# Clamping both variances at zero on VectorE instead of ScalarE, in two residual convolutions with group norms

## The chip, the cores and the metric

One core of one Trainium2 chip runs the kernel. The metric is the device time of one execution in microseconds (us); less is better.

## The reference

The input x is 32 x 384 x 56 x 56, float32. Two layers follow each other, each x + conv(group norm(x)), with 32 groups of 12 channels:

```python
def _gn(v, G=32, eps=1e-5):
    g = v.reshape(B_, G, C_ // G, H_, W_)
    m = jnp.mean(g, axis=(2, 3, 4), keepdims=True)
    s = jnp.var(g, axis=(2, 3, 4), keepdims=True)
    return ((g - m) / jnp.sqrt(s + eps)).reshape(v.shape)

x = x + _L0_conv_ref(_gn(x), L0_conv_pe, L0_conv_weight, L0_conv_bias)
x = x + _L1_conv_ref(_gn(x), L1_conv_k)
```

Layer 0 adds pe (one value for each channel and row), convolves each channel circularly along H with 56 taps, and adds a bias. Layer 1 is a 3x3 convolution of each channel. Each variance is formed as the mean of the squares minus the square of the mean, so rounding could make it negative: hence a clamp at zero ahead of the root.

## The kernel before, in words

**Tiles.** A unit u is one group of 12 channels for 16 of the 32 images; there are 64. Image rows lie on partitions, even and odd columns in the two halves of the 128 partitions. A unit is 5.4 MB in one of 6 buffers X; the normalised unit goes to one of 3 buffers XN. A convolution of a channel is a set of matmuls of 64-partition pieces with band matrices W0 or W1.

**Phases and slots.** All engines walk the same list of phases v, each with 12 slots i, one for each channel. In phase v TensorE convolves unit v by layer 0, one channel a slot (line 415). Layer 1 lags by 30 slots, so in slot 6 of phase v it begins unit v-2 (line 382, centre; 390 and 398, neighbours), where it waits for the whole XN of that unit from GpSimd and ScalarE. In slot 3 it sums the statistics of layer 0 for unit v+1 over the partitions, in slot 9 those of layer 1 for unit v-1.

**VectorE**, in program order: in even slots it adds a pair of layer 1's channels from PSUM to X (line 331, which waits for line 398), in two of three slots layer 0's (line 322). In slot 3 it takes 3 of 9 image statistics of unit v+2 (bn_stats, line 273, at the first of which it waits for that unit's load), then variance(0, v+1): PSQ (line 290) and, behind a wait for its own semaphore, VAR[0] (line 293). In slot 4, behind the adds, scale(0, v+1) takes the reciprocal of STD (line 304). variance(1, v-1) is VAR[1] (line 296) in slot 9, and scale(1, v-1) is in slot 10 behind that slot's two adds. When v is odd it also sums a new W0 in slot 7 (line 284). For the first two units of layer 0 it normalises 5 of the 16 images itself (line 311).

**ScalarE** takes the squares of all 16 images in layer 1 (line 532) and squares and sums of 7 images in layer 0 (lines 528, 529); between them stand mean (lines 551, 554: copies the mean and squares it from PSUM) and deviation (lines 558, 560: clamps VAR, takes its root into STD). It normalises 2 images a unit (line 567).

**GpSimd** computes SHIFT (line 640) as soon as SCALE is there, then normalises 14 of 16 images (line 644), alternating between layer 0 and layer 1 of a phase.

**SyncE** issues all loads and stores of X in six parts a unit: a part is reloaded behind its store, which waits for line 331; W0, W1, the constant rows and GAIN go on the same queue.

Of the kernel before, what the change touches and what calls it, by code (L numbers as in the profile page):

```python
# [35 lines left out]
EARLY_SPLIT = {(0, 0): (6, 11), (0, 1): (6, 11)}  # L36
ACT_NORM = NB - 11
ADDS = 8

ONE = H  # L40
OUT = H + 1
# [5 lines left out]
ALU = mybir.AluOpType  # L47
ACT = mybir.ActivationFunctionType
# [7 lines left out]
def residual_convs(nc, x_h, w0_h, w1_h, marks_h, out_h):  # L56
    with ExitStack() as ctx:
        def sb(name, shape, dtype=F32):
            return ctx.enter_context(nc.sbuf_tensor(name, shape, dtype))
# [4 lines left out]
        def sem(name):  # L64
            return ctx.enter_context(nc.semaphore(name))
# [11 lines left out]
        VAR = [sb(f"VAR{l}", [128, NB]) for l in range(2)]  # L77
# [34 lines left out]
        var_ready = [sem(f"var{l}_ready") for l in range(2)]  # L112
        var_clamped = [sem(f"var{l}_clamped") for l in range(2)]
# [61 lines left out]
        def _(sp):  # L175
# [35 lines left out]
            def move_gain(u):  # L211
                sp.wait_ge(x1_done, ADDS * (u + 1))
                if u >= 1:
                    sp.wait_ge(gain_summed, u)
                sp.dma_start(GAIN[:].rearrange("c b v -> c (b v)"),
                             X[u % NX][ONE:SIDE + ONE + 1:SIDE].rearrange("p c b v -> p c (b v)")).then_inc(gain_moved, 16)
# [43 lines left out]
        def _(dve):  # L260
# [26 lines left out]
            def variance(l, u):  # L287
                dve.wait_ge(msq_ready[l], u + 1)
                if l == 0:
                    nc.vector.scalar_tensor_tensor(out=PSQ[:], in0=total0[:, :, 2], scalar=-1.0 / HALF, in1=MSQ[0][:],  # L290
                                                   op0=ALU.mult, op1=ALU.subtract).then_inc(part_ready, 1)
                    dve.wait_ge(part_ready, u + 1)
                    nc.vector.scalar_tensor_tensor(out=VAR[0][:], in0=total0[:, :, 0], scalar=-1.0 / HALF, in1=PSQ[:],
                                                   op0=ALU.mult, op1=ALU.add).then_inc(var_ready[0], 1)
                else:
                    nc.vector.scalar_tensor_tensor(out=VAR[1][:], in0=total1[:, :, 0], scalar=-1.0 / HALF, in1=MSQ[1][:],
                                                   op0=ALU.mult, op1=ALU.subtract).then_inc(var_ready[1], 1)

            def scale(l, u):
                dve.wait_ge(std_ready[l], u + 1)  # L300
                if u >= 2:
                    dve.wait_ge(xn_pool[l], u - 1)
                    dve.wait_ge(xn_act[l], u - 1)
                nc.vector.reciprocal(SCALE[l][u % 2][:], STD[l][:]).then_inc(scale_ready[l], 1)  # L304
# [34 lines left out]
            for v in PHASES:  # L339
                for i in range(CG):  # L340
                    n = CG * v + i
                    if i % 2 == 0:
                        add_conv1((n - LAG) // 2 - 1)
                    if i % 3 > 0 and exists(v):
                        add_conv0(n)
                    if i == 0 and exists(v + 1):
                        statistics(v + 1, 3)
                    if i == 5 and exists(v - 1):
                        sum_gain(v - 1)
                    if i == (7 if v > 0 else 1) and rows_group(v - 1) is not None:  # L350
                        sum_w0(rows_group(v - 1))
                    if i == 3 and exists(v + 2):
                        statistics(v + 2, 0)
                    if i == 3 and exists(v + 1):
                        variance(0, v + 1)
                    if i == 4 and exists(v + 1):
                        scale(0, v + 1)
                        normalise_early(0, v + 1)
                    if i == 6 and exists(v + 2):
                        statistics(v + 2, 1)  # L360
                    if i == 8 and exists(v + 2):
                        statistics(v + 2, 2)
                    if i == 9 and exists(v - 1):
                        variance(1, v - 1)
                    if i == 10 and exists(v - 1):
                        scale(1, v - 1)
                        normalise_early(1, v - 1)
# [137 lines left out]
        def _(act):  # L505
# [8 lines left out]
            def statistics(l, u, images):  # L514
                for b in images:
                    images_read[0] += 1
                    if b == 0:
                        if l == 0:
                            act.wait_ge(x_loaded[u % NX], 16 * PARTS * (u // NX + 1))
                        else:  # L520
                            act.wait_ge(x1_done, ADDS * (u + 1))
                        if u >= 2:
# [31 lines left out]
                nc.scalar.activation(MSQ[l][:], means[l], ACT.Square).then_inc(msq_ready[l], 1)  # L554

            def deviation(l, u):
                act.wait_ge(var_ready[l], u + 1)
                nc.scalar.activation(VAR[l][:], VAR[l][:], ACT.Relu).then_inc(var_clamped[l], 1)
                act.wait_ge(var_clamped[l], u + 1)
                nc.scalar.activation(STD[l][:], VAR[l][:], ACT.Sqrt, bias=TINY).then_inc(std_ready[l], 1)  # L560

# [30 lines left out]
            for v in PHASES:  # L592
# [4 lines left out]
                if v < EARLY and exists(v + 1):  # L597
                    squares(v + 1)
                    mean(0, v + 1)
                    deviation(0, v + 1)  # L600
                    normalise(0, v + 1)
# [10 lines left out]
                if v >= EARLY and exists(v + 1):  # L612
                    deviation(0, v + 1)
                if exists(v - 1):
                    statistics(1, v - 1, range(12, 16))
                if v < EARLY and exists(v - 1):
                    mean(1, v - 1)
                    deviation(1, v - 1)
# [92 lines left out]
```

## Time and profile before

| | |
|---|---|
| median of 3 runs | 1315.28 us (1314.0 to 1315.46) |
| profiled execution, own time | 1313.22 us |
| its span, first to last instruction | 1311.4 us |
| busy: TensorE matmul | 1267.1 us, 97% |
| busy: VectorE | 1141.7 us, 87% |
| busy: ScalarE | 1142.6 us, 87% |
| busy: GpSimd | 1102.3 us, 84% |
| mean granted TensorE clock | 0.995 of 2.4 GHz |
| DMA | 402.67 MB, 307 GB/s |

The durations below come from the profiled execution; an effect is added to its own time or, what is the same, to the median with the difference of 2.1 us kept. Matmuls are pipelined and overlap, so TensorE's busy share doesn't say that it is never waiting.

### The profile page before, as it was taken

What the parts mean: (1) busy time and instruction counts of PE and PEld (TensorE: products, weight loads), DVE (VectorE), ACT (ScalarE), POOL (GpSimd) and SP (SyncE); (2) the same over time, 40 slices, a digit from 0 to 9 for tenths busy, and PEclk for the clock granted to TensorE, in tenths of its full rate; (3) what the DMA queues carried; (4) which work ended last, traced back from release to release, by engine and by line L of the source; (5) the groups of instructions that cost most, each with busy time, mean ns of one, the idle gap of its engine ahead of it and who ended that gap; (6) DMA issues with size and microseconds to landing.
All of it is one profiled execution on the core that took longest, in us unless ns stands there. A gap on an engine that the chain in (4) does not pass through costs nothing.

```text
span 1311.4 us, 41868 instructions
## 1 busy us (share of the span) xinstructions
PE 1267.1 (97%) x14848; PEld 723.0 (55%) x14848; DVE 1141.7 (87%) x1921; ACT 1142.6 (87%) x4644; POOL 1102.3 (84%) x1910
## 2 busy tenths in 40 slices
PE   3699999999999999999999999999999999999998
PEld 1255555555555555555555555555555555555655
DVE  6778999988899899899988889999988998988853
ACT  4679999999999999999999999999999999999740
POOL 1588988988988999898898998989989899988942
PEclk9899999999999999999999999999999999999999
DMA  9469999999999999999999999999999999998433
GB/s 373 149 226 329 324 314 330 323 332 330 328 318 316 330 331 328 332 328 312 331 324 323 328 332 317 323 329 321 331 332 329 317 325 331 327 329 304 178 149 149
DMA packets 123361, 402.67 MB, mean 307 GB/s; under 512 B 15120, under 2 KB 16656, under 8 KB 123152
## 3 DMA queue, kind: packets, MB, share of 16 engines
q1 hardware_dynamic: 123104, 399.99, 87.4%
q8 instruction: 118, 1.93, 0.6%
q14 instruction: 91, 0.75, 0.2%
q10 hardware_dynamic: 48, 0.01, 0.0%
HBM read 220.85 MB, written 176.16 MB: 303 GB/s over the span
## 4 chain that ended last, share of the span: by engine, by line
PE 92%; POOL 3%; DMA 2%; DVE 1%; issue 1%; SPq 0%; ACT 0%; DVEq 0%; POOLq 0%; ACTq 0%
PE conv L390 26%; PE conv L415 22%; PE conv L382 21%; PE conv L398 20%; POOL XN L644 3%; DMA X<-x 2%; PE sums L472 1%; DVE X L322 1%; PE sums L439 1%; PE sums L450 0%; SPq L178 0%; PE sums L432 0%; DVE ST L273 0%; PE sums L455 0%; PE sums L447 0%
## 5 line engine op out<-in xcount | busy, mean ns | idle before, releaser
L644 POOL TENSOR_SCALAR XN<-X,NEG,SCALE 128x336 f32<-128x336 f32 x1776 | 1078.1, 626 | 22.7 <-PE conv L398 22.3
L390 PE MATMUL conv<-XN,W 64*56 64x448 f32 x3072 | 741.9, 541 | 0.1
L415 PE MATMUL conv<-XN,W 64*57 64x448 f32 x3072 | 722.8, 543 | 11.5 <-POOL XN L644 6.2
L382 PE MATMUL conv<-XN,W 64*56 64x448 f32 x3072 | 720.2, 541 | 3.4 <-POOL XN L644 2.8
L398 PE MATMUL conv<-XN,W 64*56 64x432 f32 x3072 | 714.8, 527 | 0.0
L331 DVE TENSOR_TENSOR X<-conv,X 128x896 f32<-128x896 f32 x384 | 415.1, 1081 | 105.2 <-PE conv L398 101.2
L532 ACT ACTIVATE SKIP<-X 128x336 bf16<-128x336 f32 x1024 | 478.1, 471 | 0.0
L322 DVE TENSOR_TENSOR X<-conv,X 128x896 f32<-128x896 f32 (+1 forms) x512 | 424.0, 829 | 8.0 <-PE conv L415 8.0
L415 PEld LDWEIGHTS conv<-XN,W 64*57 64x57 f32 x3072 | 202.4, 128 | 157.9 <-issue 116.0
L273 DVE BATCH_NORM_STATS2 ST<-X 128x6 f32<-128x336 f32 x593 | 264.4, 490 | 26.9 <-DMA X<-x 26.8
L398 PEld LDWEIGHTS conv<-XN,W 64*56 64x56 f32 x3072 | 234.8, 127 | 92.3 <-issue 50.9
L390 PEld LDWEIGHTS conv<-XN,W 64*56 64x56 f32 x3072 | 219.3, 126 | 95.1 <-PE conv L382 27.6
L382 PEld LDWEIGHTS conv<-XN,W 64*56 64x56 f32 x3072 | 196.1, 126 | 94.1 <-issue 57.2
L528 ACT ACTIVATE SKIP<-X 128x336 bf16<-128x336 f32 x431 | 201.6, 468 | 4.8 <-DMA X<-x 4.8
L529 ACT ACTIVATE SKIP<-X 128x336 bf16<-128x336 f32 x431 | 201.6, 468 | 0.0
L532 ACT ACTIVATION_READ_ACCUMULATOR SKIP<-X 128x1 f32 x1024 | 194.9, 190 | 0.0
L567 ACT ACTIVATE XN<-X,SHIFT,SCALE 128x336 f32<-128x336 f32 x262 | 160.0, 660 | 24.4 <-POOL SHIFT L640 21.6
L640 POOL TENSOR_TENSOR SHIFT<-NEG,SCALE 128x2 f32<-128x2 f32 (+1 forms) x128 | 25.4, 198 | 160.7 <-DVE SCALE L304 150.4
L551 ACT ACTIVATE NEG<-sums 128x16 f32<-128x16 f32 x128 | 23.6, 184 | 82.4 <-PE sums L455 49.1
L529 ACT ACTIVATION_READ_ACCUMULATOR SKIP<-X 128x1 f32 x431 | 80.7, 187 | 0.0
L528 ACT ACTIVATION_READ_ACCUMULATOR SKIP<-X 128x1 f32 x431 | 80.7, 187 | 0.0
L472 PEld LDWEIGHTS sums<-W 64*58 64x58 f32 x768 | 33.0, 132 | 27.0 <-issue 24.7
(40 smaller groups left out, 549.3 us busy)
## 6 DMA issues: line engine op xcount, KB each, us to landing
X<-x SPq DMA_DIRECT2D x384, 448.0 KB, 5.4
out<-X SPq DMA_DIRECT2D x384, 448.0 KB, 4.3
W<-w SPq DMA_DIRECT2D x32, 1008.0 KB, 8.7
W<-w SPq DMA_DIRECT2D x32, 354.0 KB, 6.7
GAIN<-X SPq DMA_DIRECT2D x64, 42.0 KB
W<-ROWS SPq DMA_DIRECT2D x124, 1.3 KB
W<-ROWS ACTq DMA_DIRECT2D x4, 1.3 KB
MARKS<-marks SPq DMA_DIRECT2D x1, 57.5 KB, 1.9
```

Source lines behind the costliest of these rows:

```text
L273: last = nc.vector.bn_stats(ST0[u % 2][:, b].rearrange("p a s -> p (a s)"), X[u % NX][:, :, b, :])
L322: nc.vector.tensor_tensor(x, conv0[:, n % 3 + 1 - channels:n % 3 + 1, 0:N], x, ALU.add).then_inc(x1_done, 1)
L331: nc.vector.tensor_tensor(x, conv1[pair % 2][:, :, 0:N], x, ALU.add).then_inc(x2_done, 1)
L382: nc.tensor.matmul(conv1[q // 2 % 2][LIVE[s], q % 2, 0:N], W1[u // 2 % 2][PART[s], c, 1, :], normalised(1, u)[PART[s], c].rearrange("p b v ...
L390: nc.tensor.matmul(conv1[q // 2 % 2][LIVE[s], q % 2, 0:N], W1[u // 2 % 2][PART[1 - s], c, 2 - 2 * s, :], normalised(1, u)[PART[1 - s], c]. ...
L398: nc.tensor.matmul(bank[:, :, 1 - s:V - s], W1[u // 2 % 2][PART[1 - s], c, 2 * s, :], normalised(1, u)[PART[1 - s], c, :, s:V - 1 + s], st ...
L415: nc.tensor.matmul(conv0[WIDE[s], n % 3, 0:N], W0[u // 2 % 2][PART[s], c, 1:OUT + 1], normalised(0, u)[PART[s], c].rearrange("p b v -> p ( ...
L528: nc.scalar.activation(skip(), x, ACT.Square, accum_out=st[:, b, 0, 0:1])
L529: nc.scalar.activation(skip(), x, ACT.Copy, scale=1.0 / HALF, accum_out=st[:, b, 0, 1:2]).then_inc(act_images, 1)
L532: nc.scalar.activation(skip(), x, ACT.Square, accum_out=ST1[u % 2][:, b:b + 1]).then_inc(act_images, 1)
L567: last = nc.scalar.activation(normalised(l, u)[:, :, b, :], X[u % NX][:, :, b, :], ACT.Identity, bias=SHIFT[l][u % 2][:, at:at + 1], scale ...
L644: last = nc.gpsimd.tensor_scalar(normalised(l, u)[:, :, b, :], X[u % NX][:, :, b, :], negative_mean(l, u)[:, b:b + 1], SCALE[l][u % 2][:, ...
```

## The change

`CLAMPED` names both layers. For these, VectorE computes max(VAR, 0) in place right behind the variance, after a wait for its own `var_ready`, and raises `var_clamped`; ScalarE waits for that before the root and no longer applies Relu. `var_ready` is raised by the unclamped variance as before, and TensorE's waits on it are unchanged.

```diff
--- before.py
+++ after.py
@@ -36,6 +36,7 @@
 EARLY_SPLIT = {(0, 0): (6, 11), (0, 1): (6, 11)}
 ACT_NORM = NB - 11
 ADDS = 8
+CLAMPED = (0, 1)
 
 ONE = H
 OUT = H + 1
@@ -292,9 +293,17 @@
                     dve.wait_ge(part_ready, u + 1)
                     nc.vector.scalar_tensor_tensor(out=VAR[0][:], in0=total0[:, :, 0], scalar=-1.0 / HALF, in1=PSQ[:],
                                                    op0=ALU.mult, op1=ALU.add).then_inc(var_ready[0], 1)
+                    if 0 in CLAMPED:
+                        clamp(0, u)
                 else:
                     nc.vector.scalar_tensor_tensor(out=VAR[1][:], in0=total1[:, :, 0], scalar=-1.0 / HALF, in1=MSQ[1][:],
                                                    op0=ALU.mult, op1=ALU.subtract).then_inc(var_ready[1], 1)
+                    if 1 in CLAMPED:
+                        clamp(1, u)
+
+            def clamp(l, u):
+                dve.wait_ge(var_ready[l], u + 1)
+                nc.vector.tensor_scalar(VAR[l][:], VAR[l][:], 0.0, None, ALU.max).then_inc(var_clamped[l], 1)
 
             def scale(l, u):
                 dve.wait_ge(std_ready[l], u + 1)
@@ -554,8 +563,9 @@
                 nc.scalar.activation(MSQ[l][:], means[l], ACT.Square).then_inc(msq_ready[l], 1)
 
             def deviation(l, u):
-                act.wait_ge(var_ready[l], u + 1)
-                nc.scalar.activation(VAR[l][:], VAR[l][:], ACT.Relu).then_inc(var_clamped[l], 1)
+                if l not in CLAMPED:
+                    act.wait_ge(var_ready[l], u + 1)
+                    nc.scalar.activation(VAR[l][:], VAR[l][:], ACT.Relu).then_inc(var_clamped[l], 1)
                 act.wait_ge(var_clamped[l], u + 1)
                 nc.scalar.activation(STD[l][:], VAR[l][:], ACT.Sqrt, bias=TINY).then_inc(std_ready[l], 1)
```

## Rows read from the trace of the kernel before

PE is TensorE, PEld its weight loads, DVE VectorE, ACT ScalarE, POOL GpSimd, SPq the queue of SyncE.

**Rows 1.** Waits of the whole run: total us, times, longest us.

```profile
POOL SHIFT L640 <- DVE SCALE L304: 150.4, 121, 19.2
...
DVE X L331 <- PE conv L398: 101.2, 122, 2.0
...
DVE ST L273 <- DMA X<-x: 26.8, 28, 6.5
...
PEld conv L382 <- POOL XN L644: 15.4, 39, 3.2
...
POOL SHIFT L640 <- PE conv L398: 10.2, 6, 2.3
...
DVE SCALE L304 <- ACT STD L560: 1.5, 2, 0.9
```

**Rows 2.** Timeline of VectorE, slots 9 and 10 of an even phase: start, us.

```profile
619.83 0.14 DVE L296 SCALAR_TENSOR_TENSOR VAR<-sums,MSQ 128x16 f32<-128x16 f32 x1
620.68 1.09 DVE L331 TENSOR_TENSOR X<-conv,X 128x896 f32<-128x896 f32 x1 [0.71 <-PE conv L398]
...
622.69 0.24 DVE L304 RECIPROCAL SCALE<-STD 128x16 f32<-128x16 f32 x1
```

**Rows 3.** Timeline of GpSimd: layer 1's XN in two successive phases.

```profile
623.25 8.49 POOL L644 TENSOR_SCALAR XN<-X,NEG,SCALE 128x336 f32<-128x336 f32 x14
...
642.51 8.49 POOL L644 TENSOR_SCALAR XN<-X,NEG,SCALE 128x336 f32<-128x336 f32 x14
```

**Rows 4.** Timeline of TensorE's weight loads: slot 6 of two successive phases.

```profile
631.80 0.18 PEld L382 LDWEIGHTS conv<-XN,W 64*56 64x56 f32 x4
...
651.06 0.13 PEld L382 LDWEIGHTS conv<-XN,W 64*56 64x56 f32 x2 [0.24 <-POOL XN L644]
```

**Rows 5.** Timeline of VectorE, slots 3 to 10 of an odd phase.

```profile
629.33 0.15 DVE L290 SCALAR_TENSOR_TENSOR PSQ<-sums,MSQ 128x16 f32<-128x16 f32 x1
629.52 0.17 DVE L293 SCALAR_TENSOR_TENSOR VAR<-sums,PSQ 128x16 f32<-128x16 f32 x1
630.37 1.09 DVE L331 TENSOR_TENSOR X<-conv,X 128x896 f32<-128x896 f32 x1 [0.68 <-PE conv L398]
...
639.89 0.14 DVE L296 SCALAR_TENSOR_TENSOR VAR<-sums,MSQ 128x16 f32<-128x16 f32 x1
639.97 1.07 DVE L331 TENSOR_TENSOR X<-conv,X 128x896 f32<-128x896 f32 x1
```

**Rows 6.** Waits between 130 and 1240 us: total us, times, longest us.

```profile
ACT VAR L558 <- DVE VAR L296: 7.4, 28, 0.4
PEld sums L430 <- ACT SKIP L532: 6.2, 29, 0.2
```

**Rows 7.** Groups by line: count, busy us, mean ns, idle before.

```profile
L558 ACT ACTIVATE VAR<-VAR 128x16 f32<-128x16 f32 x128 | 26.6, 208 | 10.4 <-DVE VAR L296 8.1 <-DVE VAR L293 2.1
```

**Rows 8.** Timeline of VectorE in an odd phase with a late x load.

```profile
591.25 0.51 DVE L273 BATCH_NORM_STATS2 ST<-X 128x6 f32<-128x336 f32 x1 [1.13 <-DMA X<-x]
...
591.87 0.17 DVE L293 SCALAR_TENSOR_TENSOR VAR<-sums,PSQ 128x16 f32<-128x16 f32 x1
591.96 1.08 DVE L331 TENSOR_TENSOR X<-conv,X 128x896 f32<-128x896 f32 x1
...
601.47 0.15 DVE L296 SCALAR_TENSOR_TENSOR VAR<-sums,MSQ 128x16 f32<-128x16 f32 x1
```

**Rows 9.** Single lines: counts, duration in ns min/median/max, forms.

```profile
L311 DVE TENSOR_SCALAR XN<-X,NEG,SCALE x10: 449/601/756, 20.2 to 34.7; 128x336 f32<-128x336 f32 x10
...
L644 POOL TENSOR_SCALAR XN<-X,NEG,SCALE x6: 620/692/917, 20.5 to 24.0; 128x336 f32<-128x336 f32 x6
...
L644 POOL TENSOR_SCALAR XN<-X,NEG,SCALE x1597: 616/625/635, 99.7 to 1199.8; 128x336 f32<-128x336 f32 x200
```

**Rows 10.** Timeline of GpSimd: the instruction running behind two of VAR[1]'s starts.

```profile
601.18 0.62 POOL L644 TENSOR_SCALAR XN<-X,NEG,SCALE 128x336 f32<-128x336 f32 x1
...
640.05 0.63 POOL L644 TENSOR_SCALAR XN<-X,NEG,SCALE 128x336 f32<-128x336 f32 x1
```

## The prediction

> **What bounds the kernel now.** I read the list of waits of the whole run first. It should show whether TensorE waits for data, as its 97% busy share suggests it doesn't. It names few waits of its own [rows 1]: 39 weight loads of line 382 waited for GpSimd's XN, and the counterparts are GpSimd waiting for the reciprocal of VectorE (121 times) and VectorE's line 331 waiting for line 398 of TensorE (122 times). That is a ring, so I followed it in the timeline of one period.
>
> In a phase with even v (619.83 to 631.80) VectorE computes VAR[1], is idle for 0.71 us until TensorE has finished a pair of channels, adds it (line 331), adds conv0 (line 322), and takes the reciprocal at 622.69 [rows 2]. GpSimd then normalises 14 images, 623.25 + 8.49 = 631.74, and TensorE's first weight load of that unit of layer 1 is at 631.80, 0.06 us after the end [rows 3, 4]. One period later GpSimd ends at 642.51 + 8.49 = 651.00, and the load is at 651.06. Both gates open when GpSimd ends, so the period of 19.26 us is that of the ring: TensorE slot 6 to slot 10, two adds, reciprocal, 14 images, TensorE slot 6. The busy share hides this, as matmuls overlap each other. Whatever delays the reciprocal of layer 1 in slot 10 delays the kernel.
>
> What sets that reciprocal differs by phase. For odd v (I call these weight phases, since VectorE also sums W0 in them) VectorE is late: line 331 starts at 639.97, 0.08 us behind the start of VAR[1] at 639.89 and with no idle ahead of it [rows 5]. In the even phases there is 0.71 us of idle at the same place [rows 2]. The count of weight phases is seen from ScalarE, which has to wait for VAR[1] in them only: 28 times between 130 and 1240 us [rows 6], with two more in the first phases by the same pattern, my estimate: 30.
>
> **ScalarE's part.** Removed are 128 activations of 0.208 us, 26.6 us of ScalarE [rows 7]. VectorE's reciprocal waited for STD only 2 times in the whole run, 1.5 us in all [rows 1]. So the root is ready early elsewhere, and the 26.6 us buy nothing but ScalarE idle time. At the very start, where the root is waited for, I take a gain of 0.1 us, an estimate: a clamp of about 0.15 us replaces one of 0.21. If this cover were wrong, the cost of ScalarE would show in TensorE's sums; that is a rival below. The DMA queues, SP and GpSimd's own program are not edited, and nothing is moved past them.
>
> **VectorE's part.** Added are 128 clamps of 128x16, each behind a wait for VectorE's own semaphore. The nearest pair for that wait is PSQ then VAR[0]: starts at 629.33 and 629.52 [rows 5], so a clamp can start 0.19 us after VAR starts. A free one of that size takes 0.15 to 0.17 us, and the following add starts about 0.08 us after its predecessor's start. Without any blocking, line 331 behind VAR comes 0.19 + 0.08 = 0.27 us behind VAR's start where it was 0.08: 0.19 us a clamp. Behind the clamp, line 331, line 322 and the reciprocal are queued, and GpSimd waits for that one.
>
> In even phases the second clamp is hidden by the 0.71 us of idle behind VAR[1] [rows 2]; I take the first as hidden likewise, as line 331 waited for line 398 122 times [rows 1], which is 3.8 times in each pair of phases. In weight phases the first clamp (VAR[0], slot 3) is hidden too where the idle behind it is long, 0.68 us at 630.37 [rows 5]. It isn't where the x load was late: there line 331 follows at 0.09 us, 591.96 behind 591.87 [rows 8]. The second clamp (VAR[1], slot 9) has no cover in any weight phase.
>
> **The clamp against GpSimd.** The only VectorE instructions of the clamp's kind, tensor_scalar from SBUF to SBUF, are those of line 311 at the start: 449 ns at best, 601 in the middle, 756 at worst for one shape, and the GpSimd instructions of line 644 beside them took 692 in the middle and 917 at worst, against 616 to 635 over 1597 of them later [rows 9]. So this kind and GpSimd's hold each other up. GpSimd is normalising, image behind image, whenever a clamp comes. The price of a clamp thus lies between 0.19 us (free) and that plus one GpSimd instruction, 0.19 + 0.63 = 0.82 us. The Trainium skill, page "SBUF — State Buffer", section "Who interferes with whom", says that tensor_scalar can run in a mode that uses the port pair shared with GpSimd, and that whichever starts second is blocked until the first ends. The stretched rows agree with it, though for 336 elements, not for 16.
>
> I take the blocked value. At 639.89 + 0.19 = 640.08 a GpSimd instruction has just started, at 640.05, and runs to 640.68 [rows 10]. Let through then, the clamp ends about 640.70, and line 331 starts at about 640.63, where it was 639.97: 0.66 us. If the first clamp has made VectorE 0.1 us late, the second still ends with that GpSimd instruction, so the first adds nothing there. After a late x load GpSimd's grid is another one, since it starts right behind the reciprocal: VAR[1] at 601.47 [rows 8] gives 601.47 + 0.19 = 601.66, where GpSimd's instruction from 601.18 has 0.14 us left [rows 10], no longer than the clamp takes, so +0.2 for this clamp and about +0.2 for the first: 0.4 us. I count 6 such phases, by the 6 times that SHIFT waited for line 398 [rows 1].
>
> **Sum.** 24 x 0.66 = 15.8, and 6 x 0.4 = 2.4, less 0.1 at the start: +18.1 us. The profiled execution has a span of 1311.4 us and took 1313.22 with what lies around it; it becomes 1331.3. The median of the runs is 1315.28, 2.1 above it, so I forecast 1333.4 us, 1.4% slower.
>
> **Rivals.**
> *The clamp isn't blocked.* At 640.08 the GpSimd instruction is 0.03 us old; if it doesn't hold the port yet, or 16 elements don't take the port at all, each clamp costs 0.19. Then 30 x 0.19 = 5.7, and first clamps without cover in about 12 of the 25 to 28 weight phases with a late load (28 waits for x [rows 1]) add 12 x 0.19 = 2.3: +7.9, 1323.2 us. For it speaks that only long instructions are shown blocked; against it that those of 336 elements went from 449 to 756 ns, 0.31 us of waiting, beside GpSimd [rows 9].
>
> *Hidden: the clamp costs VectorE one issue step.* If the wait is passed without draining, a clamp costs the 0.08 us by which line 331 follows VAR[1] [rows 5]: 30 x 0.08 = 2.4, 1317.7 us, not to be told from no change. Against it stands the 0.19 us of PSQ and VAR[0], the same wait. The Trainium skill, page "VectorE: DVE Perf Modes", section on the TRN2 errata, gives an SBUF-to-SBUF instruction of VectorE 58 cycles plus its elements and one of ScalarE 224 plus them; by that, an estimate from the page, the move trades 0.2 us for 0.08 and the sum would be near that of this rival. ScalarE's 0.208 us agrees with it.
>
> *Faster: ScalarE's relief reaches TensorE.* TensorE's first weight load for the sums in slot 3 waited for ScalarE 29 times, 6.2 us [rows 6]. If these are true waits on the path, 0.21 us each goes, and with the clamps hidden: 1315.3 - 6.2 = 1309.1 us. It decides only from the point where slot 3 runs later than the gate at slot 6 allows. Against it: the longest of them is 0.2 us, as even as a plain issue step, and the gate opens by GpSimd's end [rows 4].
>
> That the change doesn't do what it says I rule out: both branches are conditioned on the tuple that holds both layers.
>
> **How the numbers follow.** Blocked (1333.4): 0.63. Unblocked (1323.2): 0.22. Hidden (1317.7): 0.07. Faster (1309.1): 0.04. Worse than blocked: 0.04, if GpSimd also loses 0.07 us at each clamp under its XN of layer 1 (692 against 625 ns [rows 9], 62 times, 4.3 us) and first clamps without cover cost 0.6 in a few phases, some 4 us more: 1342. A measurement of this kernel can tell about 0.2%, 2.6 us, from no change. The range leaves out the hidden and the faster case and reaches from below the unblocked one to this last: 1320 to 1342. Faster 0.04, same 0.07, slower 0.89.
>
> **What would show it.** Right: a clamp in weight phases with a duration of 0.5 to 0.65 us, against some 0.15 where GpSimd is idle; line 331 in slot 10 about 0.7 us behind VAR[1]; GpSimd's end and TensorE's load of line 382 still 0.06 us apart; alternate periods of 19.16 and 19.9 us; the even phases' idle behind VAR cut but not gone; ScalarE with 27 us less busy and no shorter kernel. Unblocked: all clamps at 0.15 us, alternate periods of 19.16 and about 19.45. Wrong altogether: the load at slot 6 clearly later than GpSimd's end, which would mean that TensorE or a transfer sets the pace, or periods of 19.2 in all phases.

## The result and the profile after

| | before | after |
|---|---|---|
| median | 1315.37 us of 4 (1314.0 to 1317.44) | 1345.35 us of 4 (1340.54 to 1355.23) |
| ratio, 95% interval | | 1.024 [1.0211, 1.0269] |
| profiled execution, own time | 1313.22 us | 1340.54 us |
| its span | 1311.4 us | 1338.7 us |

The kernel became 30.0 us slower by the medians. The profiled execution is the fastest of the four of after, so the trace accounts for 27.3 us of the 30.0.

The page of after, busy time of each engine and the chain of waits by engine:

```profile
PE 1287.4 (96%) x14848; PEld 690.1 (52%) x14848; DVE 1191.4 (89%) x2049; ACT 1115.7 (83%) x4516; POOL 1096.2 (82%) x1910
...
PE 75%; DVE 11%; DMA 6%; issue 4%; POOL 3%; SPq 1%; DVEq 0%; ACT 0%; POOLq 0%; ACTq 0%
```

VectorE has 49.7 us more busy time (1141.7 before), ScalarE 26.9 less (1142.6), and GpSimd 6.1 less. The chain that ended last now runs through VectorE for 11% of the span. The new instruction, by single line (duration in ns min/median/max) and as a group (busy us, mean ns, idle before it):

```profile
L306 DVE TENSOR_SCALAR VAR<-VAR x128: 174/402/1344, 19.6 to 1302.4; 128x16 f32<-128x16 f32 x128
```

```profile
L306 DVE TENSOR_SCALAR VAR<-VAR 128x16 f32<-128x16 f32 x128 | 54.9, 429 | 4.4
...
L654 POOL TENSOR_SCALAR XN<-X,NEG,SCALE 128x336 f32<-128x336 f32 x1776 | 1072.2, 623 | 20.7 <-PE conv L407 20.5
```

One clamp takes 174 ns at best and 1344 at worst, with the same shape each time. GpSimd's own instruction is not longer: 623 ns, against 626 (1078.1 us over the same 1776) before.

An ordinary weight phase of after, slots 9 and 10 of VectorE (start, us), then GpSimd, then TensorE's weight loads of slot 6 in the next phase and two phases behind that. Line 340 is line 331 of before, 331 is 322, 313 is 304, 391 is 382, 654 is 644.

```profile
495.99 0.14 DVE L299 SCALAR_TENSOR_TENSOR VAR<-sums,MSQ 128x16 f32<-128x16 f32 x1
496.17 0.53 DVE L306 TENSOR_SCALAR VAR<-VAR 128x16 f32<-128x16 f32 x1
496.61 1.08 DVE L340 TENSOR_TENSOR X<-conv,X 128x896 f32<-128x896 f32 x1
497.62 1.07 DVE L331 TENSOR_TENSOR X<-conv,X 128x896 f32<-128x896 f32 x1
498.61 0.24 DVE L313 RECIPROCAL SCALE<-STD 128x16 f32<-128x16 f32 x1
```

```profile
496.06 0.62 POOL L654 TENSOR_SCALAR XN<-X,NEG,SCALE 128x336 f32<-128x336 f32 x1
...
499.17 8.45 POOL L654 TENSOR_SCALAR XN<-X,NEG,SCALE 128x336 f32<-128x336 f32 x14
```

```profile
507.67 0.13 PEld L391 LDWEIGHTS conv<-XN,W 64*56 64x56 f32 x2 [0.20 <-POOL XN L654]
...
546.66 0.13 PEld L391 LDWEIGHTS conv<-XN,W 64*56 64x56 f32 x2 [0.20 <-POOL XN L654]
```

The clamp starts 0.18 us behind VAR[1] and ends at 496.70, 0.02 us behind GpSimd's instruction (496.06 + 0.62 = 496.68). Line 340 stands 0.62 us behind VAR[1]; it was 0.08 [rows 5]. GpSimd ends at 507.62 and TensorE loads at 507.67: the same gate as before [rows 3, 4]. The pair of phases takes 546.66 - 507.67 = 38.99 us, where it took 38.42 before.

In an even phase the second clamp is cheap, and the 0.71 us of idle [rows 2] has only shrunk to 0.45. VectorE, then the GpSimd instruction that runs when the clamp starts:

```profile
514.91 0.14 DVE L299 SCALAR_TENSOR_TENSOR VAR<-sums,MSQ 128x16 f32<-128x16 f32 x1
515.09 0.18 DVE L306 TENSOR_SCALAR VAR<-VAR 128x16 f32<-128x16 f32 x1
515.72 1.09 DVE L340 TENSOR_TENSOR X<-conv,X 128x896 f32<-128x896 f32 x1 [0.45 <-PE conv L407]
```

```profile
514.61 0.62 POOL L654 TENSOR_SCALAR XN<-X,NEG,SCALE 128x336 f32<-128x336 f32 x1
```

That instruction has about 0.14 us left (514.61 + 0.62 = 515.23), and the clamp gets through behind it, at hardly more than its free price.

A weight phase with a late load of x is another matter. VectorE in slots 3 and 9, GpSimd beside the second clamp, then GpSimd's XN of layer 1 and TensorE's load of slot 6 that follow the first clamp:

```profile
248.75 0.51 DVE L274 BATCH_NORM_STATS2 ST<-X 128x6 f32<-128x336 f32 x1 [1.33 <-DMA X<-x]
...
249.57 0.57 DVE L306 TENSOR_SCALAR VAR<-VAR 128x16 f32<-128x16 f32 x1
250.06 1.08 DVE L340 TENSOR_TENSOR X<-conv,X 128x896 f32<-128x896 f32 x1
...
259.75 1.34 DVE L306 TENSOR_SCALAR VAR<-VAR 128x16 f32<-128x16 f32 x1
261.00 1.07 DVE L340 TENSOR_TENSOR X<-conv,X 128x896 f32<-128x896 f32 x1
```

```profile
258.63 1.23 POOL L654 TENSOR_SCALAR XN<-X,NEG,SCALE 128x336 f32<-128x336 f32 x2
259.83 0.63 POOL L654 TENSOR_SCALAR XN<-X,NEG,SCALE 128x336 f32<-128x336 f32 x1
260.43 0.63 POOL L654 TENSOR_SCALAR XN<-X,NEG,SCALE 128x336 f32<-128x336 f32 x1
```

```profile
241.67 8.45 POOL L654 TENSOR_SCALAR XN<-X,NEG,SCALE 128x336 f32<-128x336 f32 x14
```

```profile
251.25 0.16 PEld L391 LDWEIGHTS conv<-XN,W 64*56 64x56 f32 x2 [1.16 <-issue]
```

Both clamps cost here. The second starts 0.11 us before the GpSimd instruction ahead of it ends (258.63 + 1.23 = 259.86, two instructions), isn't let through there nor behind the next (260.46), and ends with the one after that, 260.43 + 0.63 = 261.06.

The first clamp reaches TensorE by another way than GpSimd. XN was ready at 241.67 + 8.45 = 250.12, but the load comes at 251.25, 1.13 us later. It comes 0.11 us behind the end of line 340 (250.06 + 1.08 = 251.14), the add that empties the PSUM buffer of layer 1: in the code TensorE waits for it too, by `x2_done`. From about 130 us on, 11 of 57 slot 6 loads come 0.53 or 1.13 us behind GpSimd's end, and each of them 0.11 to 0.12 us behind the end of line 340's add. The kernel before has 7 such loads, by 0.28 to 1.09 us.

The waits of the whole run (total us, times, longest us), after and, last, one line of before:

```profile
POOL SHIFT L650 <- DVE SCALE L313: 173.3, 116, 19.4
...
DVE X L340 <- PE conv L407: 74.8, 109, 2.0
...
ACT STD L570 <- DVE VAR L306: 37.1, 42, 1.7
...
PEld conv L391 <- DVE X L340: 27.2, 73, 1.3
...
DVE ST L274 <- DMA X<-x: 23.1, 27, 6.8
POOL SHIFT L650 <- PE conv L407: 22.8, 11, 2.6
...
DVE SCALE L313 <- ACT STD L570: 0.7, 2, 0.4
```

```profile
PEld conv L382 <- DVE X L331: 8.3, 43, 0.2
```

SHIFT waited for TensorE's last matmul 11 times, 22.8 us; before 6 times, 10.2 us [rows 1]. Line 340's idle is down from 101.2 to 74.8 us. GpSimd waits 22.9 us longer for the reciprocal. Line 391 waits for line 340 73 times, 27.2 us, where it was 43 times, 8.3 us. Waits for a late x are no more frequent than before. Between 130 and 1240 us, before and after:

```profile
DVE ST L273 <- DMA X<-x: 18.8, 25, 1.9
```

```profile
DVE ST L274 <- DMA X<-x: 15.2, 24, 1.3
```

By my reading of the slot 6 loads over the whole trace, the 27.3 us are: 1.9 before the steady phases (layer 1 of unit 3 begins at 131.79 us, before at 129.92), 28.5 pairs of phases x 0.57 = 16.2 (57 phases of 19.2 us from there on), and about 9.3 more in phases with a late load. In those, 11 pairs took 39.8 to 41.0 us instead of 38.99; before, 7 pairs took 38.9 to 39.7 instead of 38.42.

### The profile page after: what moved, and what is told of

Same layout as the page of the kernel before. It is cut to its first block, busy times and chain, and to the rows that moved or that the text cites. A ratio compares the mean times of both kernels' runs of the same rounds, so it can differ in the third digit from the quotient of the medians.

```text
span 1338.7 us, 41868 instructions
## 1 busy us (share of the span) xinstructions
PE 1287.4 (96%) x14848; PEld 690.1 (52%) x14848; DVE 1191.4 (89%) x2049; ACT 1115.7 (83%) x4516; POOL 1096.2 (82%) x1910
## 4 chain that ended last, share of the span: by engine, by line
PE 75%; DVE 11%; DMA 6%; issue 4%; POOL 3%; SPq 1%; DVEq 0%; ACT 0%; POOLq 0%; ACTq 0%
PE conv L399 19%; PE conv L424 19%; PE conv L391 19%; PE conv L407 15%; DMA X<-x 6%; DVE X L340 4%; DVE X L331 4%; POOL XN L654 3%; DVE ST L274 2%; PE sums L481 1%; DVE NEG L280 0%; PE sums L448 0%; SPq L179 0%; PE sums L459 0%; PE sums L441 0%
## 5 line engine op out<-in xcount | busy, mean ns | idle before, releaser
L340 DVE TENSOR_TENSOR X<-conv,X 128x896 f32<-128x896 f32 x384 | 414.2, 1079 | 75.3 <-PE conv L407 74.8
L407 PEld LDWEIGHTS conv<-XN,W 64*56 64x56 f32 x3072 | 219.2, 127 | 87.9 <-issue 58.5
L399 PEld LDWEIGHTS conv<-XN,W 64*56 64x56 f32 x3072 | 214.1, 126 | 93.4 <-PE conv L391 27.4
L391 PEld LDWEIGHTS conv<-XN,W 64*56 64x56 f32 x3072 | 194.0, 126 | 130.2 <-issue 74.7
L570 ACT ACTIVATE STD<-VAR,MARKS 128x16 f32<-128x16 f32 x128 | 38.5, 301 | 37.7 <-DVE VAR L306 37.1
```

The costliest lines, as they stand in the source:

```text
L340: nc.vector.tensor_tensor(x, conv1[pair % 2][:, :, 0:N], x, ALU.add).then_inc(x2_done, 1)
L391: nc.tensor.matmul(conv1[q // 2 % 2][LIVE[s], q % 2, 0:N], W1[u // 2 % 2][PART[s], c, 1, :], normalised(1, u)[PART[s], c].rearrange("p b v ...
L399: nc.tensor.matmul(conv1[q // 2 % 2][LIVE[s], q % 2, 0:N], W1[u // 2 % 2][PART[1 - s], c, 2 - 2 * s, :], normalised(1, u)[PART[1 - s], c]. ...
L407: nc.tensor.matmul(bank[:, :, 1 - s:V - s], W1[u // 2 % 2][PART[1 - s], c, 2 * s, :], normalised(1, u)[PART[1 - s], c, :, s:V - 1 + s], st ...
```

## The experiments

Each run stands against runs of the kernel before on the same chip, with the 95% interval of the ratio.

| run | median us | before us | ratio | less before |
|---|---|---|---|---|
| e1_first | 1325.39 | 1314.24 | 1.0072 [1.0047, 1.0097] | +11.2 |
| e2_second | 1328.12 | 1314.24 | 1.0097 [1.0066, 1.0127] | +13.9 |
| e3_psum | 1322.24 | 1314.24 | 1.0066 [1.0049, 1.0083] | +8.0 |
| e4_before_small_w | 1308.79 | 1316.45 | 0.9939 [0.9924, 0.9954] | -7.7 |
| e5_after_small_w | 1328.89 | 1316.45 | 1.0092 [1.0077, 1.0107] | +12.4 |
| e6_before_recip_first | 1311.9 | 1316.45 | 0.9961 [0.9947, 0.9975] | -4.5 |
| e7_after_recip_first | 1331.84 | 1316.45 | 1.0122 [1.0101, 1.0144] | +15.4 |
| e8_two_inputs | 1345.46 | 1313.5 | 1.0233 [1.0202, 1.0264] | +32.0 |
| e9_after_shifted | 1324.65 | 1313.5 | 1.0073 [1.0052, 1.0095] | +11.2 |
| e10_before_shifted | 1308.44 | 1313.5 | 0.9957 [0.994, 0.9975] | -5.1 |
| e11_both_edits | 1304.31 | 1313.5 | 0.9923 [0.9906, 0.994] | -9.2 |
| e12_psum_both_edits | 1309.92 | 1314.91 | 0.9956 [0.9942, 0.997] | -5.0 |

### One clamp at a time

The changed kernel, with one layer's clamp left on ScalarE.

```diff
-CLAMPED = (0, 1)
+CLAMPED = (0,)
```

> Only VAR[0] is clamped on VectorE, VAR[1] stays with ScalarE. Theory (the clamp waits for the running GpSimd instruction, and is paid where VectorE has no idle behind it): paid in part in all 30 weight phases (0.1 to 0.2 us, as line 331 of slot 4 was already near its limit) and by 0.6 us or more in some 10 phases with a late x load: 8 to 14 us above before. Rival (an extra instruction and its wait, no blocking): 12 phases x 0.19 = 2 us. Rival (cost only through ScalarE's order): 0.

```diff
-CLAMPED = (0, 1)
+CLAMPED = (1,)
```

> Only VAR[1] is clamped on VectorE. Theory: weight phases pay 0.45 to 0.66 us each, a clamp there lasts 0.5 to 0.75 us, 14 to 20 us above before; no clamp of 1.3 us. Rival (no blocking): 30 x 0.19 = 6 us and clamps of 0.17 us. If the excess of the changed kernel (30 us) is a plain sum, this one and the kernel with VAR[0] alone add up to 30; if late loads compound both, they add up to less.

e1 came out in its range (+11.2), e2 just under its own (+13.9), which its interval still reaches. The clamps, by single line in e1, then in e2:

```profile
L306 DVE TENSOR_SCALAR VAR<-VAR x64: 174/436/935, 19.4 to 1240.8; 128x16 f32<-128x16 f32 x64
```

```profile
L306 DVE TENSOR_SCALAR VAR<-VAR x64: 175/238/646, 59.9 to 1290.5; 128x16 f32<-128x16 f32 x64
```

Alone, the second clamp costs 0.66 us a pair of phases (39.08), and it never takes more than 0.65 us. Over 28.5 pairs that would be 18.8 us. It comes out lower since part of what late loads cost the kernel before is gone: only 3 slot 6 loads stand clearly behind GpSimd's end, against 7. The first clamp, which I had costed at nearly nothing, costs 11.2 us, and its 18 late slot 6 loads all stand 0.12 us behind an add of line 340. The two sum to 25.1 of the 30.0. The 4.9 between them are within the intervals, and by the spans of the profiled executions the sum is 12.1 + 14.4 = 26.5 of 27.3. So a cost that arises only where both are there isn't shown, though clamps of 1.34 us stand only there.

### The same clamp from PSUM

All 128 clamps and their waits stay. The unclamped variances are written to spare columns of PSUM, and the clamp reads them there; TensorE's wait that protects these columns goes on to `var_clamped`.

```diff
+        RAW = [sums[:, ROWS_END + 2 + l * NB:ROWS_END + 2 + (l + 1) * NB] for l in range(2)]
...
-                nc.vector.tensor_scalar(VAR[l][:], VAR[l][:], 0.0, None, ALU.max).then_inc(var_clamped[l], 1)
+                nc.vector.tensor_scalar(VAR[l][:], RAW[l], 0.0, None, ALU.max).then_inc(var_clamped[l], 1)
...
-                pe.wait_ge(rows_copied if l == 2 else var_ready[l], u + 1)
+                pe.wait_ge(rows_copied if l == 2 else var_clamped[l], u + 1)
```

> As the changed kernel, but the unclamped variances lie in PSUM and the clamp reads from there into SBUF; TensorE's sums wait for the clamp. Same place, same wait, same count of VectorE instructions. Theory (port pair shared with GpSimd): all clamps last about 0.17 us, 6 to 10 us above before, so 20 to 24 us of the 30 vanish. Rival (the wait for its own semaphore and the extra instruction are the cost, whatever they read): stays at 25 to 30 us above before.

```profile
L307 DVE TENSOR_SCALAR VAR<-sums x128: 174/175/177, 19.7 to 1280.1; 128x16 f32<-128x16 f32 x128
```

+8.0 us, and not one of the 128 is above 177 ns: the blocking is gone with the SBUF source alone, and with it 22 of the 30 us. What is left is the price of an extra instruction with its wait, at 38.59 us a pair and with late loads that are still there.

### Two SBUF inputs

The clamp as a tensor_tensor, max with a tile of zeros.

```diff
-                nc.vector.tensor_scalar(VAR[l][:], VAR[l][:], 0.0, None, ALU.max).then_inc(var_clamped[l], 1)
+                nc.vector.tensor_tensor(VAR[l][:], VAR[l][:], ZERO[:], ALU.max).then_inc(var_clamped[l], 1)
```

> As the changed kernel, but the clamp is a tensor_tensor max of VAR with a tile of zeros, both in SBUF. If two SBUF inputs hold up GpSimd and are held up like the clamp's own kind: clamps of 0.17 to 0.75 us, ending just behind a GpSimd instruction, and 25 to 30 us above before. If only the one-input kind is held up: clamps of 0.17 us and 6 to 10 us above before, as with the variances in PSUM.

```profile
L307 DVE TENSOR_TENSOR VAR<-VAR,ZERO x128: 174/395/1347, 19.7 to 1309.2; 128x16 f32<-128x16 f32 x128
```

+32.0 us, and the same spread of durations: this form waits for GpSimd just as tensor_scalar does.

### Without most of the weight traffic

W0 and W1 are loaded whole for the first two groups only, and one channel of twelve after that. This leaves out most of the weight loads, and later groups compute with older weights. First the kernel before, then the changed one.

```diff
-sp.dma_start(W0[g % 2][:], w0_h[g])
+sp.dma_start(W0[g % 2][:, 0:CG if g < 2 else 1], w0_h[g][:, 0:CG if g < 2 else 1])
```

(and the same for W1)

> The kernel before, but from the third group on only one of 12 channels of W0 and W1 is loaded (the others keep older weights): the bursts ahead of the weight phases' x loads are gone. Theory (late x loads come from these bursts and cost the kernel before 4 to 5 us): 4 to 6 us under before, all pairs of phases 38.42 us. Rival (late loads come from x and out alone): within 2 us of before.

> The same small W loads in the changed kernel. Theory (10 of the 30 us are late loads whose delay the clamps round up to whole GpSimd instructions): only the plain 0.57 us in each of 30 weight phases is left, 17 us above the kernel before with small W loads, and its executions spread by under 0.4% where those of the changed kernel spread by 1.1%. Rival (the excess of late phases is not from the loads): 25 to 30 us above it.

The waits for x all but vanish; the line is that of e4, then of e5:

```profile
DVE ST L273 <- DMA X<-x: 8.3, 4, 6.8
```

```profile
DVE ST L274 <- DMA X<-x: 8.1, 2, 7.2
```

The kernel before gained 7.7 us, more than I expected, so late loads cost it that much. Between e4 and e5 the change costs 20.1 us, where I expected 17. The steady pairs of phases take 39.08 against 38.42, which is 0.66 as predicted and not 0.57: here 27 of the second clamps start at most 0.013 us before the end of a GpSimd instruction, miss it, and wait for the whole next one. By their spans it is 1327.9 - 1306.0 = 21.9: 28.5 x 0.66 = 18.8, and 2.9 us at the start (layer 1 of unit 3 begins at 132.37 against 129.45) make 21.7, near it. The remaining 30.0 - 20.1 = 9.9 us, give or take 5 by the intervals, need late loads.

### The reciprocal ahead of line 322

In slot 10 the reciprocal of layer 1 is moved between the two adds, in the kernel before and in the changed one.

```diff
                         add_conv1((n - LAG) // 2 - 1)
+                    if i == 10 and exists(v - 1):
+                        scale(1, v - 1)
                     if i % 3 > 0 and exists(v):
                         add_conv0(n)
...
                     if i == 10 and exists(v - 1):
-                        scale(1, v - 1)
                         normalise_early(1, v - 1)
```

> The kernel before, with layer 1's reciprocal in slot 10 between the two adds instead of behind both. Theory (a ring through that reciprocal sets the period): the ring is 1.0 us shorter a phase until the next limit, TensorE's own 18.8 to 19.0 us, comes up: 10 to 25 us under before. Rival (TensorE or the transfers, 0.95 of the queues' time, set the period): within 3 us of before, with TensorE's load at slot 6 clearly later than GpSimd's end.

> The same reordering in the changed kernel. Theory: the ring has 1.0 us to give, so the second clamp's 0.6 us is covered; the first clamp's delays in phases with a late load stay: 0 to 12 us above the kernel before with the reordering, and below the changed kernel by 20 us or more. Rival: 25 to 30 us above the reordered kernel before, as VectorE's added time itself would be the cost.

Both missed. e6 gained 4.5 us where I expected 10 or more: line 383 (382 of before) no longer waits for XN, but pairs take 38.38 us, only 0.04 less, and 2.9 us are gained before the steady phases (layer 1 of unit 3 begins at 126.98 against 129.92). So something else stands right below GpSimd's gate, which I hadn't seen. GpSimd's XN of layer 1, VectorE's add of slot 4 and TensorE's load in e6:

```profile
563.69 8.49 POOL L645 TENSOR_SCALAR XN<-X,NEG,SCALE 128x336 f32<-128x336 f32 x14
```

```profile
571.28 1.09 DVE L331 TENSOR_TENSOR X<-conv,X 128x896 f32<-128x896 f32 x1 [0.77 <-PE conv L399]
```

```profile
572.49 0.21 PEld L383 LDWEIGHTS conv<-XN,W 64*56 64x56 f32 x4
```

XN is done at 572.18, and TensorE comes 0.31 us later, with no wait for it. It comes 0.12 us behind the end of line 331, 571.28 + 1.09 = 572.37, and so it is, within 0.01 us, in all 57 phases: the add that empties the PSUM buffer is the other limit. In e7 it comes 0.8 us later in such a phase (XN done at 610.97 + 8.49 = 619.46, load at 620.27), and the kernel still takes 19.9 us more than e6, where I expected at most 12. Its waits between 130 and 1240 us say why:

```profile
PEld conv L392 <- DVE X L340: 20.6, 81, 0.6
...
PEld conv L425 <- DVE X L331: 14.3, 28, 0.7
```

In e6 it was 42 and 16 times, 8.1 and 8.0 us. VectorE's lateness reaches TensorE by a second path, through adds that free PSUM late. The reciprocal isn't the only way out of the clamp, and the edit takes 13.5 us off the changed kernel but doesn't heal it.

### Moving the wait for the x load

ScalarE takes the statistics of 8 images of layer 0 in odd units and 6 in even ones, instead of 7 in all; VectorE the rest.

```diff
-            return NB if l == 1 else EARLY_STATS[u] if u < len(EARLY_STATS) else ACT_STATS
+            return NB if l == 1 else EARLY_STATS[u] if u < len(EARLY_STATS) else ACT_STATS + (1 if u % 2 else -1)
```

> The changed kernel, with ScalarE taking the statistics of 8 images of odd units and 6 of even ones instead of 7 of each, so VectorE has one image (0.41 us) less ahead of slot 9 in weight phases and one more in the others, where it idles. Theory (the clamps are paid since VectorE has no idle in weight phases): the second clamp is let through one GpSimd instruction earlier and mostly covered: 10 to 20 us under the changed kernel's 30. Rival (the cost sits in the GpSimd instruction that is held up, or in ScalarE's wait): within 5 us of the changed kernel.

> The same shift of one image in the kernel before. Theory: weight phases are 0.10 us longer than the others in the kernel before as VectorE is 0.15 us late there; that goes: 2 to 5 us under before. Rival: no change, if these 0.10 us are TensorE's own.

The sizes are as expected, or nearly (e10 gained 5.1 us, I expected 2 to 5), by luck: the mechanism isn't. I wanted to make VectorE earlier at the second clamp; pairs of phases stayed at 39.00 and 38.42. What the edit did is empty slot 3 of odd phases of its statistic, and with it of the wait for the x load. VectorE in slot 3 of an odd phase of e9:

```profile
557.25 0.61 DVE L331 TENSOR_TENSOR X<-conv,X 128x448 f32<-128x448 f32 x1
557.89 0.18 DVE L291 SCALAR_TENSOR_TENSOR PSQ<-sums,MSQ 128x16 f32<-128x16 f32 x1
558.10 0.17 DVE L294 SCALAR_TENSOR_TENSOR VAR<-sums,PSQ 128x16 f32<-128x16 f32 x1
558.31 0.68 DVE L306 TENSOR_SCALAR VAR<-VAR 128x16 f32<-128x16 f32 x1
```

No wait for x is left between 130 and 1240 us, in place of 24 in the changed kernel. So this pair is a second measurement without late loads, with the computation whole: 1324.65 - 1308.44 = 16.2 us for the change, which is 28.5 x 0.57. The excess of 30.0 - 16.2 = 13.8 us, again give or take 5, goes with them. In neither e9 nor e5 does a slot 6 load of the steady phases stand more than 0.15 us behind GpSimd's end.

### Both edits, and the PSUM clamp on top

> The kernel before with both the shifted image and the reciprocal of layer 1 between the adds. If the two limits are separate: 6 to 9 us under before. If TensorE's own pace is the next limit for each: no more than the better of the two alone, 4 to 5 us.

> The clamps on VectorE with the unclamped variances in PSUM, together with the shifted image and the reciprocal between the adds. Theory (a free clamp costs 0.2 us of VectorE, and the two edits give VectorE idle in weight phases): within 3 us of the kernel before with both edits, so 6 to 10 us under before. Rival (VectorE's own time is the limit in every phase): 30 x 0.2 to 60 x 0.2, 6 to 12 us above the kernel before with both edits.

e11 (kernel before with both edits, clamp on ScalarE) takes 1304.31 us. It beats both kernels: 9.2 us under before, where the two gains sum to 9.6. They remove different things: the shifted image removes what late loads cost, the reordering shortens the start. e12 adds the PSUM clamp and is 0.0033 in ratio above e11 (0.9956 against 0.9923), 4.3 us, between what the two cases expected. A pair takes 38.59 against 38.42 in e11: 0.17 us in each of 30 weight phases, 5 us. Even a clamp that is never blocked costs VectorE's chain its issue and wait there.

## Why the prediction was wrong, point by point

**What bounds the kernel: right in ordinary phases, incomplete in the others.** There GpSimd's end and the slot 6 load are 0.05 us apart in after too, and the period rose by what the reciprocal of slot 10 was late. But slot 6 has a second gate, the add of slot 4 that empties the PSUM buffer. It stands 0.04 us a pair below the first (e6), and behind a late load it is the later one. My own sign of being wrong, a load clearly later than GpSimd's end, holds in 11 of 57 phases of after, and what sets the pace there is VectorE.

**ScalarE's part: right.** 26.9 us less busy time bought nothing. The reciprocal still waited for STD only twice, 0.7 us. ScalarE now stands idle for the clamps 42 times, 37.1 us, and nobody waits for that.

**The clamp is blocked by GpSimd: right, and shown** by e3, which changes only where the clamp reads and writes its input, and takes 22 us off. The Trainium skill, page "SBUF — State Buffer", section "Who interferes with whom", says that tensor_scalar can take the port pair shared with GpSimd, that a tensor_tensor with both inputs in SBUF contends with a GpSimd instruction that reads SBUF, and that whoever issues second is fully blocked while the first runs. The runs agree down to 16 elements: 0.53 us behind VAR[1] here, 1347 ns at most in e8, 177 at most from PSUM. They differ in one point, and there the measurement decides: the end of the instruction that came first doesn't always let the clamp through. In after 15 of 128 clamps were blocked by a later one as well.

**24 x 0.66 = 15.8: the price right.** It measured 0.57 us a pair in after and e9, and 0.66 in e2 and e5. The count is another matter. I took 30 weight phases less 6; of 28.5 pairs, 11 were dear, so that 17 or 18 ordinary ones at 0.57 make about 10. My account above gives 0.57 to all 28.5 pairs, 16.2, and to late loads only what goes beyond it. That this is near 15.8 is in part luck. The even phases hid theirs as forecast.

**6 x 0.4 = 2.4: this is the step that failed.** It should have stood for all that the change does where the x load is late, and by e9 with e10 and e5 with e4 those phases carry 10 to 14 us. (By the profiled execution, which is faster than the median, it is 9.3.) I went wrong in three ways:
- *The first clamp.* With no idle behind it, it isn't 0.2 but up to the rest of an instruction, 0.57 at 249.57. I also let it act through the reciprocal alone. It acts through the add behind it, on which TensorE's slot 6 waits: all 11 dear loads stand 0.11 to 0.12 us behind that add. e1, which has this clamp alone, costs 11.2 us.
- *The second clamp.* I saw 0.14 us left of GpSimd's instruction and let the clamp through. For 0.14 that holds: in after all 31 clamps that started with 0.13 to 0.17 us left got through, in 0.20 us at most. But in 10 phases of after the second clamp came with 0.11 us left, and there it missed that end each time. It then waits one instruction more, 0.11 + 0.62 = 0.73, or even two, 1.34 us at 259.75.
- *The count.* I took the 6 phases of before as given. After has 11 dear ones, and e1 18. VectorE didn't wait for x more often, 24 times between 130 and 1240 us against 25 before. But the clamp takes the idle that covered short waits: before, a wait of 0.70 us left its pair of phases at 38.43 us (from 535.33 on); in after, one of 0.73 us makes a pair of 39.86 (from 272.05 on). That late loads are needed for the excess is shown by e5 and e9. Whether some also land later because of the change stays open.

**-0.1 us at the start: wrong sign.** The trace of after lost 1.9 us before the steady phases, and e5 2.9 against e4. I had looked at ScalarE's gain only. How much of it the clamps cost isn't shown: 1.4 of the 1.9 us are there at 72 us already, behind clamps of 0.35 us at most, and e10, which has no clamps on VectorE, is itself 0.8 us later there than the kernel before.

**The rivals.** Unblocked (1323.2) would have needed clamps of 0.17 us; e3 is that kernel, and its +8.0 us is near the 7.9 of this rival. Hidden (1317.7) is out: even in e12 a free clamp costs 0.17 us, not 0.08. Faster (1309.1) is out: TensorE still waits for ScalarE in slot 3, 28 times and 6.0 us between 130 and 1240 us, as before [rows 6], so these waits weren't what ScalarE's Relu had cost. Worse than blocked (1342) came nearest, but half of it is not what happened: GpSimd lost nothing at its end (623 ns against 626), so its 4.3 us don't exist. Its other half, first clamps without cover, was put at 4 us; it names part of what the late phases cost, but not the second clamps that miss an end.

**Left open.** Why a clamp with 0.11 us left misses an end that one with 0.13 us left makes: two clamps of e7 got through unblocked, or nearly, with 0.03 and 0.07 us left, so it is no fixed threshold. And why 6 of 128 clamps waited one instruction more than that. All six missed the end of the 13th of a unit's 14 GpSimd instructions and came through with the 14th; e7 has 15 more such and e8 10, but other clamps make that end, and no run changed it alone. And why the executions of after differ by 1.1%, where those of e5, without late loads, agree within 0.1%: this points to the loads, but which of them it is wasn't tried.

## What to carry to other kernels

A small SBUF-to-SBUF tensor_scalar or a two-input instruction of VectorE beside a busy GpSimd cost the rest of GpSimd's running instruction here, and one more where little of it was left. Keep such work on ScalarE or let it read PSUM, and price it place by place, by whether its engine has idle behind it there. Follow every output of the delayed engine to its consumer, buffers it frees as well as results it computes: here the add that empties PSUM mattered beside the reciprocal. Where a transfer lands just in time, the idle that would cover the added work is already used up, so don't take the count of dear phases from the trace before. And an engine with 27 us freed is no gain when the chain doesn't run through it.

## What the runs showed of the hardware that I hadn't expected

- Blocked clamps end 0.03 to 0.05 us behind the end of a GpSimd instruction, never in the middle of one (496.70 against 496.68; 261.09 against 261.06), by my reading of all 128 in after.
- How much of GpSimd's instruction is left decides the price. In after all 12 clamps that came with 0.09 to 0.11 us left missed its end, and all 31 that came with 0.13 to 0.17 us left made it. 6 of 128 missed one end more: at worst 1.34 us for 16 elements.
- GpSimd isn't slowed by the 128 clamps: its 1776 instructions take 623 ns on average, where they took 626.
- A source in PSUM makes the same clamp immune: 174 to 177 ns over 128.
- VectorE's reciprocal, SBUF to SBUF too, showed no such stretching. In before and after GpSimd waits for it and stood idle at 126 of 128; but in e6, 57 of 128 started with more than 0.26 us left of a GpSimd instruction and took 0.23 to 0.24 us.
